# A narrowing on two column halves and a widening of six full passes and one shared step

**Profiler page.** How to read it: one execution, slowest core, us unless ns; L and a number is a source line. 1 busy time by engine, 2 the same in 40 slices (tenths; PEclk the granted TensorE clock), 3 DMA queues, 4 the chain that set the end, 5 groups by cost and what they waited for, 6 DMA issues and landing times. The chain is left out here.

```text
span 3775.6 us, 89125 instructions
## 1 busy us (share of the span) xinstructions
PE 3412.7 (90%) x33112; PEld 2879.4 (76%) x33112; DVE 2563.1 (68%) x4519; ACT 2049.7 (54%) x3393; POOL 1362.7 (36%) x1402
## 2 busy tenths in 40 slices
PE   6999999999999999999995999969999986666666
PEld 6988888888888888888883777759999983333333
DVE  3646556455465465554553889858888868998997
ACT  3554554554545444555441555547767655666666
POOL 4424334244243342442331455400000005666665
PEclk9999999999999999999997999989999997887887
DMA  2332443154333432443325554456566547644441
GB/s 79 58 62 77 79 109 72 32 115 78 67 81 65 111 68 40 106 81 65 58 57 120 219 199 192 163 125 141 123 130 134 120 102 162 132 122 109 108 101 51
DMA packets 309814, 388.20 MB, mean 103 GB/s; under 512 B 182006, under 2 KB 273370, under 8 KB 304090
## 3 DMA queue, kind: packets, MB, share of 16 engines
q1 hardware_dynamic: 309466, 383.50, 43.0%
HBM read 219.87 MB, written 163.58 MB: 102 GB/s over the span
## 5 line engine op out<-in xcount | busy, mean ns | idle before, releaser
L627 ACT ACTIVATE c_lin<-c_ph,c_coef 128x384 f32<-128x384 f32 x1152 | 717.6, 669 | 633.1 <-PE c_ph L481 629.8
L727 DVE TENSOR_TENSOR c_s<-c_lin,c_ph 128x384 f32<-128x384 f32 x1152 | 638.4, 554 | 502.0 <-ACT c_lin L627 492.1
L493 PEld LDWEIGHTS c_pv<-c_w,c_s 128*96 128x96 f32 x9216 | 845.6, 165 | 4.8
L493 PE MATMUL c_pv<-c_w,c_s 128*96 128x96 f32 x9216 | 847.8, 248 | 0.0
L391 POOL CAST c_x_hi<-c_xn 96x384 fp32r<-96x384 f32 x384 | 193.2, 503 | 1212.4 <-ACT c_xn L619 1208.8
L619 ACT ACTIVATE c_xn<-c_px,c_shift,c_rstd 96x384 f32<-96x384 f32 x384 | 254.0, 662 | 346.1 <-PE c_px L464 345.0
L476 PE MATMUL c_ph<-c_x_hi,c_w_hi 97*128 97x384 f32 x1152 | 428.5, 372 | 6.8 <-issue 5.3
L393 POOL TENSOR_TENSOR c_x_lo<-c_xn,c_x_hi 96x384 fp32r<-96x384 f32 x384 | 385.2, 1003 | 30.8
L481 PE MATMUL c_ph<-c_x_lo,c_w_hi 97*128 97x384 f32 x1152 | 388.7, 337 | 0.1
L477 PE MATMUL c_ph<-c_x_hi,c_w_lo 97*128 97x384 f32 x1152 | 388.2, 337 | 0.0
L476 PEld LDWEIGHTS c_ph<-c_x_hi,c_w_hi 97*128 97x128 f32 x1152 | 217.1, 188 | 198.6 <-issue 191.9
(11 more groups left out here) (128 smaller groups left out, 6146.7 us busy)
## 6 DMA issues: line engine op xcount, KB each, us to landing
rows<-r_seg SPq DMA_DIRECT2D x64, 768.0 KB, 3.2
m_a<-rows SPq DMA_DIRECT2D x32, 1536.0 KB, 18.3
zt<-c_u SPq DMA_DIRECT2D x384, 96.0 KB, 2.2
c_z<-zt SPq DMA_DIRECT2D x32, 1152.0 KB, 10.9
c_xl<-in_x SPq DMA_DIRECT2D x8, 3072.0 KB, 10.3
c_res<-in_x SPq DMA_DIRECT2D x32, 768.0 KB, 9.3
t<-c_res SPq DMA_DIRECT2D x32, 768.0 KB, 7.1
r_t<-t SPq DMA_DIRECT2D x32, 768.0 KB, 7.7
```

The source lines that it names most:

```text
L493: last = nc.tensor.matmul(pv[0:GRID, i % 2, C * r:C * (r + 1)], s[:, i % 2, m, GRID * r:GRID * (r + 1)], w2[:, m, :], start=(m == 0), stop ...
L627: nc.scalar.activation(lin[:, m, :], ph[:, m, 0:BN], ACT.Identity, bias=coef[:, m, 1:2], scale=coef[:, m, 2:3]).then_inc(lin_ready, 1)
L727: nc.vector.tensor_tensor(s[:, i % 2, m, :], lin[:, m, :], ph[:, m, 0:BN], ALU.mult).then_inc(h_free, 1)
```

**Old kernel.**

- median of three executions: 3774.04 us (3773.31 to 3781.36)
- profiled execution: 3777.68 us, span 3775.6 us
- TensorE matmul busy: 3412.7 us (90%)
- VectorE busy: 2563.1 us (68%)
- ScalarE busy: 2049.7 us (54%)
- GpSimd busy: 1362.7 us (36%)
- mean granted TensorE clock: 0.946 of full speed

**Computes.**

```python
x = x + _L0_conv_ref(_gn(x), W1, b1, W2, b2, coef)       # group norm over 32 groups

def _L0_conv_ref(x, W1, b1, W2, b2, coef):
    h = upsample_by_2(x)                                 # by Fourier transform
    h = h @ W1.T + b1                                    # 96 -> 384, the widening
    h = coef[:, 0] + coef[:, 1] * h + coef[:, 2] * (h * h)
    h = h @ W2.T + b2                                    # 384 -> 96, the narrowing
    return low_pass(h)[:, :, ::2, ::2]                   # by Fourier transform
```

**Modification.** The widening's tiles grow from 97 to 128 rows. `w_hi` holds the high part of the weights and, in rows 96 to 127, the first third of their remainder; `x_hi` holds in those rows a second copy of the first 32 channels. `w_lo` holds the high part again and, below it, the second third of the remainder; `x_lo` holds below the remainder of the points a copy of channels 32 to 63. The last third of the remainder (32 rows) is multiplied in a step of its own: three products, one for each bank, on three different groups of 32 rows. The copies are made by a second activation on ScalarE and three copies on VectorE per block. The bias moves into the polynomial's coefficients, which are made once. The narrowing takes the 384 points as three pieces of 128, each as two halves of 64 output rows, instead of four pieces of 96. So the ring `v` holds pieces that do not match grid columns, and the first downsampling takes six products of 192 columns on the overlaps of pieces and grid columns, instead of two of 384. Its steps stand in other blocks than before, and `z` is loaded in six parts per image instead of two.

```diff
+PIECES = RB * GRID // 128
+OVERLAPS = [(j, r) for j in range(PIECES) for r in range(RB) if 128 * j < GRID * (r + 1) and GRID * r < 128 * (j + 1)]
...
-    ND = 2 * NB // CHUNK
+    ND = NB // 2
...
-    DOWN_AT = {(CHUNK * (x // 2) + 5 + x % 2): x for x in range(ND)}
-    ROWS_AT = {7: 0, 8: 1, 11: 2, 12: 3, 15: 4, 16: 5}
+    REORDER_AT, STATS_AT = 6, 8
+    DOWN_AT = {12 + x: x for x in range(ND - 2)} | {NB - 1: ND - 2, NB + 1: ND - 1}
+    ROWS_AT = {6 + f: f for f in range(NR)}
...
             def widen(g, i):
 
+                def wide(m, weight, tile, start, stop):
+
+                    return nc.tensor.matmul(ph[:, m, 0:BN], weight[:, 128 * m:128 * (m + 1)], tile[:, i % XS, :],
+                                            start=start, stop=stop)
+
+                pe.wait_ge(again_ready, g + 1)
                 pe.wait_ge(hi_ready, g + 1)
+
+                for m in range(2):
+                    pe.wait_ge(h_free, HM * g + m + 1)
+
+                    pe.sem_inc(begun, 1)
+                    wide(m, w_hi, x_hi, True, False)
+                pe.wait_ge(h_free, HM * g + HM)
+
+                pe.wait_ge(copies_ready, 3 * g + 9)
+
+                pe.sem_inc(begun, 1)
                 for m in range(HM):
-
-                    pe.wait_ge(h_free, HM * g + m + 1)
-                    out, chunk = ph[:, m, 0:BN], slice(128 * m, 128 * (m + 1))
-                    nc.tensor.matmul(out, w1_hi[:, chunk], x_hi[:, i % XS, :], start=True, stop=False)
-                    nc.tensor.matmul(out, w1_lo[:, chunk], x_hi[:, i % XS, :], start=False, stop=False)
-                    if m == 0:
-
-                        pe.wait_ge(lo_ready, g + 3)
-                    nc.tensor.matmul(out, w1_hi[:, chunk], x_lo[:, i % XS, :], start=False, stop=True).then_inc(h_full, 1)
+                    rows = slice(THIRD * m, THIRD * (m + 1))
+                    source = x_hi if m == HM - 1 else x_last
+                    nc.tensor.matmul(ph[:, m, 0:BN], w_last[rows, 128 * m:128 * (m + 1)], source[rows, i % XS, :],
+                                     start=(m == HM - 1), stop=False)
+                pe.wait_ge(lo_ready, g + 3)
+
+                pe.sem_inc(begun, 1)
+                for m in range(HM):
+                    if m == HM - 1:
+                        wide(m, w_hi, x_hi, False, False)
+                    wide(m, w_lo, x_lo, False, True).then_inc(h_full, 1)
...
-                for r in range(RB):
+                for j in range(PIECES):
                     for m in range(HM):
-                        last = nc.tensor.matmul(pv[0:GRID, i % 2, C * r:C * (r + 1)],
-                                                s[:, i % 2, m, GRID * r:GRID * (r + 1)], w2[:, m, :],
-                                                start=(m == 0), stop=(m == HM - 1))
+                        for half in range(2):
+                            at = 128 * j + SIDE * half
+                            last = nc.tensor.matmul(pv[SIDE * half:SIDE * (half + 1), i % 2, C * j:C * (j + 1)],
+                                                    s[:, i % 2, m, at:at + SIDE], w2[:, m, :],
+                                                    start=(m == 0), stop=(m == HM - 1))
                 last.then_inc(v_full, 1)
...
-                at = CHUNK * k % RING
-                for rp in range(2):
-                    r = 2 * (x % 2) + rp
-                    last = nc.tensor.matmul(pe_[SIDE * rp:SIDE * (rp + 1), 0:CHUNK * C], down_w[:, :],
-                                            v[:, at:at + CHUNK, r, :], start=True, stop=True)
+                at = 2 * x % RING
+                for n, (j, r) in enumerate(OVERLAPS):
+                    to = 2 * C * (r // 2)
+                    last = nc.tensor.matmul(pe_[SIDE * (r % 2):SIDE * (r % 2 + 1), to:to + 2 * C], down_w[:, n, :],
+                                            v[:, at:at + 2, j, :], start=(j == GRID * r // 128),
+                                            stop=(j == (GRID * (r + 1) - 1) // 128))
                 last.then_inc(d_full, 1)
...
                 act.wait_ge(lo_ready, g + i + 1)
+                act.wait_ge(copies_ready, 3 * (g + i) + 3)
+                nc.scalar.activation(x_hi[C:128, i % XS, :], px[0:THIRD, i % 2, 0:BN], ACT.Identity,
+                                     bias=shift[0:THIRD, par, b:b + 1], scale=rstd[0:THIRD, par, b:b + 1])\
+                    .then_inc(again_ready, 1)
                 nc.scalar.activation(xn[0:C, i % 2, :], px[0:C, i % 2, 0:BN], ACT.Identity,
                                      bias=shift[:, par, b:b + 1], scale=rstd[:, par, b:b + 1]).then_inc(up_free, 1)
...
                 for i in range(NB):
+                    rows = b and more and i <= 2 * NA
                     linear(base + i, 0)
-                    if i % 2:
+                    if rows and i % 2:
                         ahead(i)
-                    elif b and more and 0 < i <= 2 * NA:
+                    elif rows and i > 0:
                         keep_rows(p + 1, 1 - par, i // 2 - 1, px)
                     linear(base + i, 1)
                     linear(base + i, 2)
-                    if i % 2 == 0:
+                    if i % 2 == 0 or not rows:
                         ahead(i)
...
+            def copies(g, i):
+
+                dve.wait_ge(up_free, g + 1)
+                dve.wait_ge(x_taken, g + 1)
+
+                dve.sem_inc(begun, 1)
+                for third in range(2):
+                    nc.vector.tensor_copy(x_last[THIRD * third:THIRD * (third + 1), i % XS, :],
+                                          xn[2 * THIRD:C, i % 2, :]).then_inc(copies_ready, 1)
+                nc.vector.tensor_copy(x_lo[C:128, i % XS, :], xn[THIRD:2 * THIRD, i % 2, :]).then_inc(copies_ready, 1)
+
...
+                    if i + 1 < NB or b == 0 or more:
+                        copies(base + i + 1, (i + 1) % NB)
                     polynomial(base + i, i)
                     if i:
                         keep_narrow(base + i - 1, n, i - 1, first)
...
-    zt = nc.dram_tensor("zt", (2, SIDE, RB * PART * C), F32).ap()
+    zt = nc.dram_tensor("zt", (NB // 4, SIDE, 4 * RB * C), F32).ap()
```

More of the change, by code:

```diff
@@ L33 @@
 NB = GRID // RB
-CHUNK = 4
-PART = NB // 2
+PIECES = RB * GRID // 128
+OVERLAPS = [(j, r) for j in range(PIECES) for r in range(RB) if 128 * j < GRID * (r + 1) and GRID * r < 128 * (j + 1)]
 def row_of(i, r):
@@ L49, in resample_matrices @@
     down = (np.where(np.abs(k) == SIDE // 2, 0.5, 1.0) * np.cos(angle)).sum(-1).T / GRID
+    down_w = np.zeros((128, len(OVERLAPS), SIDE))
+    for n, (j, r) in enumerate(OVERLAPS):
+        first, end = max(128 * j, GRID * r), min(128 * (j + 1), GRID * (r + 1))
+        down_w[first - 128 * j:end - 128 * j, n, :] = down[first - GRID * r:end - GRID * r, :]
     down_h = np.zeros((GRID, SIDE))
-    for r in range(RB):
-        for i in range(NB):
-            down_h[RB * PART * (i // PART) + PART * r + i % PART, :] = down[row_of(i, r), :]
-    return {"up": np.vstack([up, up]), "down_w": down, "down_h": down_h}
+    for i in range(NB):
+        for r in range(RB):
+            down_h[2 * RB * (i // 2) + RB * (r % 2) + 2 * (r // 2) + i % 2, :] = down[row_of(i, r), :]
+    return {"up": np.vstack([up, up]), "down_w": down_w, "down_h": down_h}
 def fourier_matrices():
@@ L125, in conv_layer @@
     XS = 4
+    THIRD = C // 3
     RING = 12
     US = 4
-    ND = 2 * NB // CHUNK
+    ND = NB // 2
     RW = SIDE // 2
@@ L132, in conv_layer @@
     GN_AT = 3, 4
-    REORDER_AT, STATS_AT = 5, 7
-    DOWN_AT = {(CHUNK * (x // 2) + 5 + x % 2): x for x in range(ND)}
-    ROWS_AT = {7: 0, 8: 1, 11: 2, 12: 3, 15: 4, 16: 5}
+    REORDER_AT, STATS_AT = 6, 8
+    DOWN_AT = {12 + x: x for x in range(ND - 2)} | {NB - 1: ND - 2, NB + 1: ND - 1}
+    ROWS_AT = {6 + f: f for f in range(NR)}
+    CROWS = 4 * RB
     def fills_of(t, first):
@@ L153, in conv_layer @@
         up = sb("up", [128, GRID])
-        down_w = sb("down_w", [GRID, SIDE])
+        down_w = sb("down_w", [128, len(OVERLAPS), SIDE])
         down_h = sb("down_h", [GRID, SIDE])
@@ L157, in conv_layer @@
         image_mean = sb("image_mean", [128, 2])
-        w1 = sb("w1", [C + 1, HID0])
+        w1 = sb("w1", [C, HID0])
+        b1 = sb("b1", [128, HM])
+        slope = sb("slope", [128, HM])
+        level = sb("level", [128, HM])
         w2 = sb("w2", [128, HM, C])
@@ L162, in conv_layer @@
         ones = sb("ones", [1, 128])
-        const_v = sb("const_v", [GRID, C])
+        const_v = sb("const_v", [128, C])
         xl = sb("xl", [128, ROW])
@@ L167, in conv_layer @@
         y1b = sb("y1b", [128, 2, HALF, C])
[L168 to L172, removed]
+        w_hi = sb("w_hi", [128, HID0], F32R)
+        w_lo = sb("w_lo", [128, HID0], F32R)
+        w_last = sb("w_last", [C, HID0], F32R)
+        xn = sb("xn", [C, 2, BN])
+        x_hi = sb("x_hi", [128, XS, BN], F32R)
+        x_lo = sb("x_lo", [128, XS, BN], F32R)
+        x_last = sb("x_last", [2 * THIRD, XS, BN], F32R)
```

(128 more changed lines are left out.)

**Predicted.** TensorE was taken to bound the convolution stage; widening (0.2 to 0.35 us) and narrowing (0.25 to 0.5) less downsampling (0.12) net about 0.55, counted as 0.5 us a block, 190 us. Predicted 3580 us, range 3490 to 3690.

**After the run.** Slower: a run takes 1.4% more time than it did.

| | before | after |
|---|---|---|
| median | 3775.36 us | 3831.51 us (3822.71 to 3836.09) |
| ratio | | 1.0143, 95% interval 1.0121 to 1.0165 |
| span of the profiled execution | 3775.6 us | 3830.1 us |

(The median of before is now over four executions, one more than stood ahead of the prediction.) The trace places the whole difference in the convolution stage. The first widening starts at 64.0 us instead of 53.8, the widenings then last from the first to the last 2011 us instead of 1963, and the stage's last product ends at 2107.7 us instead of 2052.6. What follows it takes 1723 and 1722 us.

The account below looks back on a forecast made before the run.

Parts of the forecast that it names:

- The widening's term: Widening on TensorE: 1.68 us to about 1.35, plus 0.1 for added waits, a gain of 0.2 to 0.35 us.
- The narrowing's term: Narrowing on TensorE: 36 records on two column halves take 1.6, perhaps 1.9 us, for 2.13; gain 0.25 to 0.5.
- The downsampling's term: Width resampling on TensorE: 0.80 to about 1.05 us, in half the blocks, 0.12 us lost per block.
- allowance for the other engines: ScalarE 3.3, VectorE about 4.0 us a block, under 4.65; with statistics VectorE comes close, so 0.55 us becomes 0.5.
- The rival that was named: Copies delay the polynomial, widening waits for three banks: blocks of 5.5 us, 3890 us in all; slower given 0.10.

**Why the prediction of a 5% gain was wrong.**

The prediction counted on 0.5 us less per block, 190 us over 384 blocks. The kernel became 56 us slower. The main cause is the widening: its step on three row groups costs as much as the two passes that it saves and more, and the copies that feed it make TensorE wait. With the widening's change alone undone the kernel took 3739.5 us against 3831.5 with it and 3773.6 before, so this part costs 92 us, and the rest of the change is a gain of 34, with some 49 us of TensorE's standstills for want of instructions (below) still in it. With the copies and the second activation alone left out it took 3759.8 us: of the 92 us, 72 go with them, and 20 are left for the step.

- **The widening's term had the wrong sign.** It was to fall from 1.68 us to about 1.35 plus 0.1 for the waits, a gain of 0.2 to 0.35 us. Its median went to 1.82, a loss of 0.15. That is some 0.42 us a block off, 160 us, two thirds of the miss. The prediction priced the step as one pass, like the 0.19 us of the others, because three row groups run together. They do: they start 3 to 4 ns apart. What was not priced is the change between products over the whole array and products on parts of it. Full passes follow each other at 174 ns; the last ahead of the step took 268, the step 372, the first behind it 280. The step thus costs 94 + 372 + 106 = 572 ns, where three full passes cost 3 x 174 = 522. With three full passes in its place, and every wait kept, the medians were 175, 175, 174 and the kernel took 3824.9 us, about the same time with two more passes. The trace of the kernel before held the price: the first pass behind products on half the array took 284 ns against 174 for the rest, and the last narrowing record ahead of such products 178 against 85. The prediction took the mean of all nine passes, 0.19 us, and looked at neither. The Trainium skill, TensorEngine Tiling (Array Packing), section Key Properties, says that changing the tiling mode drains TensorE; the traces agree, with some 94 ns on the product ahead of a change and 106 on the first behind it.
- **The narrowing's term held.** Predicted was 1.6 to 1.9 us for 2.13; nearly all medians are 1.54 to 1.78, depending on what follows, and 2.68 in the 23 blocks where the next widening follows at once and TensorE waits. Reading the concurrency of column halves off the small products of the kernel before was sound. But the halves put a change of tiling between widening and narrowing, 94 ns, which appears in the widening's sum.
- **The downsampling's term held**: 1.05 us predicted, 1.08 to 1.13 measured, for 0.80.
- **The other engines cost more than was allowed.** The prediction saw VectorE come close and allowed 0.05 us a block, 19 us. With the copies and the second activation left out the kernel took 72 us less. The copies were put at 0.3 to 0.45 us and took 0.57 in the mean: 0.35 where GpSimd is idle, up to 1.12 where the two meet. Of 651 copies that start while an operation of GpSimd runs, 562 end 0.21 to 0.24 us after it has ended. The Trainium skill, SBUF — State Buffer, section SBUF: two separate sides, says that VectorE, in certain of its operations, and GpSimd share a pair of ports under an exclusive lock, so that the later of the two waits until the earlier has ended; the trace agrees with that, but no run here took GpSimd's work away.
- **A moved transfer was not looked at.** The new places of the steps put the load of the next residual (two transfers of 768 KB) and the first load of `z` into the same few blocks, behind the store of the residual before. TensorE's instructions come by DMA too, as packets of 16 KB some 5 to 11 us apart in such blocks; behind the burst one started 13.7 us after the one before, TensorE stood for 4.47 us and then ran at the lower clock. With only that load moved, and cut in two, the standstill went and the kernel took 3788.1 us, 43 less.
- **The preparation of constants** grew, which the prediction left out: TensorE's first product waits for VectorE until 26.0 us instead of 15.8, and the first widening starts 10 us later.

The traces of the two kernels show where the time went, taken from the start of each group of products to the start of the next over all blocks:

| us in all | before | after | change | forecast, middle of its range |
|---|---|---|---|---|
| widenings | 648 | 738 | +90 | -106 |
| narrowings | 817 | 695 | -122 | -144 |
| first downsampling | 151 | 229 | +78 | +46 |
| TensorE's other steps | 347 | 350 | +3 | |
| allowance for the other engines | | | | +19 |

The forecasts add up to 185 us less, which the prediction rounds to 190. Waits are in these times, those for VectorE and those for instructions. With 10 us at the start and 3 less at the stage's end the stage is 55 us longer. So the widening alone is 196 us from its forecast: 160 by its median, the rest by waits. What the runs measured (72 us for the copies and the activation, 43 for the burst) lies within these rows and is not to be added to them.

The rival that was named, a round of hand-offs through the polynomial at 5.5 us a block, has the waits in it but not the size: a block went from 5.11 to 5.24 us in the mean.

**What to carry to other kernels.**

Price a step on row or column groups with its changes of tiling: a lone step of one pass between full passes costs two changes, and here that took all it saved (572 ns against 522). Fill the rows with zeros, which took the same time here, or put such products side by side with others of their kind, which was not run. Price copies at what they take beside the other engines: here 0.57 us in the mean, not the 0.35 of an undisturbed one. And when steps are moved, lay the transfers of the new order side by side: a burst can starve an engine of its own instructions, which shows as idle time put down to "issue" in the middle of a group.

**What was not expected of the hardware.**

Three products of 32 rows on separate row groups start within 7 ns, yet the step lasts 372 ns from start to next start against 174 for one full pass of the same 384 columns. A copy of 32 x 384 on VectorE takes from 347 to 1124 ns, depending on GpSimd. And two transfers of 768 KB with one of 384 KB behind them left TensorE without instructions for 4.47 us, after which its granted clock was 0.50, the 1.2 GHz level.
